# A four-layer graph network: in layers 2 and 3 one tile of source rows per body of 56 is fetched by SyncE row by row

**Profiler page.** How to read it: one execution, slowest core, us unless ns; L and a number is a source line. 1 busy time by engine, 2 the same in 40 slices (tenths; PEclk the granted TensorE clock), 3 DMA queues, 4 the chain that set the end, 5 groups by cost and what they waited for, 6 DMA issues and landing times.

```text
span 8505.0 us, 173107 instructions
## 1 busy us (share of the span) xinstructions
PE 6168.8 (73%) x30588; PEld 5053.8 (59%) x30588; DVE 3947.1 (46%) x16287; ACT 1726.9 (20%) x5910; POOL 6144.8 (72%) x6457
## 2 busy tenths in 40 slices
PE   4577777777766666666656666666668999999999
PEld 2466666666655555555544444444446888888887
DVE  5677777777643333333333333333333444444444
ACT  0333333333320000000000011000111222222222
POOL 2477777777467777777767777777776777777776
PEclk9999999999965555555555555555555555555555
DMA  2222222222232222222222222222222222222222
GB/s 69 59 68 68 68 68 68 68 68 68 60 85 63 64 63 63 63 64 63 63 59 70 70 70 70 70 70 70 70 70 71 79 79 80 79 79 79 79 79 70
DMA packets 553273, 592.26 MB, mean 70 GB/s; under 512 B 251074, under 2 KB 436408, under 8 KB 552601
## 3 DMA queue, kind: packets, MB, share of 16 engines
q0 software_dynamic: 206336, 422.99, 18.2%
q1 hardware_dynamic: 249304, 117.10, 5.5%
q10 hardware_dynamic: 96960, 46.41, 2.1%
HBM read 524.46 MB, written 61.32 MB: 69 GB/s over the span
## 4 chain that ended last, share of the span: by engine, by line
POOL 39%; PE 29%; issue 18%; DVE 7%; DMA 3%; DVEq 2%; SPq 1%; ACT 1%; POOLq 1%; ACTq 0%
POOL ring L980 39%; PE bank L1356 29%; DMA ring<-h_table,idx 2%; SPq L993 1%; DVEq L292 1%; DVE U L558 1%; DVE U L557 1%; DMA U<-u_table 0%; DMA u_table<-CD 0%; POOLq L274 0%; DVE U L583 0%; DVE U L494 0%; DVE U L581 0%; DVEq L358 0%; ACT R L1250 0%
## 5 line engine op out<-in xcount | busy, mean ns | idle before, releaser
L980 POOL DMA_INDIRECT ring<-h_table,idx x4836 | 4612.1, 954 | 1813.9 <-issue 1671.0
L1356 PE MATMUL bank<-S,ring 128*128 128x32 f32 x12920 | 3082.9, 403 | 529.3 <-DMA ring<-h_table,idx 411.7
L1356 PEld LDWEIGHTS bank<-S,ring 128*128 128x128 f32 x12920 | 2876.7, 327 | 858.7 <-issue 798.7
L980 POOL DMA_INDIRECT ring<-a_table,idx x1612 | 1531.6, 950 | 514.2 <-issue 506.9
L1276 ACT ACTIVATE U<-U,eps_c 64x1 f32<-64x1 f32 x606 | 178.4, 294 | 3570.5 <-DVE U L808 3545.9
L1356 PE MATMUL bank<-S,CD 64*128 64x128 f32 x3224 | 834.9, 438 | 10.6 <-DMA S<-b_table 8.9
L1356 PE MATMUL bank<-S,ones 128*1 128x32 f32 x3224 | 235.7, 237 | 743.4 <-DMA ring<-h_table,idx 639.9
L1356 PEld LDWEIGHTS bank<-S,CD 64*128 64x128 f32 x3224 | 716.7, 324 | 90.4 <-issue 77.5
L1212 ACT ACTIVATE U<-U 128x139 f32<-128x139 f32 x1624 | 496.2, 307 | 829.3 <-DVE U L558 829.0
L1356 PEld LDWEIGHTS bank<-S,ones 128*1 128x1 f32 x3224 | 173.8, 101 | 786.3 <-issue 786.1
L505 DVE TENSOR_TENSOR S<-iota,dloc 128x128 f32<-128x128 f32 (+1 forms) x1615 | 469.1, 291 | 348.5 <-issue 333.4
(11 more groups left out here) (215 smaller groups left out, 6724.4 us busy)
## 6 DMA issues: line engine op xcount, KB each, us to landing
ring<-h_table,idx POOLq DMA_INDIRECT x4836
CD<-in_ea_rows SPq DMA_DIRECT2D x403, 64.0 KB
ring<-a_table,idx POOLq DMA_INDIRECT x1612
U<-u_table SPq DMA_DIRECT2D x1218, 8.7 KB
xh_table<-U ACTq DMA_DIRECT2D x202, 64.0 KB
U<-xh_table SPq DMA_DIRECT2D x202, 64.0 KB
U<-in_ea_cols SPq DMA_DIRECT2D x58, 154.0 KB
ea_rows<-in_ea_cols SPq DMA_DIRECT2D x58, 154.0 KB
```

The source lines that it names most:

```text
L980: g.indirect_dma_start(out=ring[:, c, j, :], out_offset=None, in_=tables[l][:, :], in_offset=bass.IndirectOffsetOnAxis(ap=idx[:, p, k:k + ...
L1356: return nc.tensor.matmul(to, l_, r_, start=start, stop=stop)
```

**Timings so far.**

- time, median of 3: 8507.73 us (8506.19 to 8510.06)
- profiled execution: time, span: 8506.95 us, 8505.0 us
- GpSimd busy: 6144.8 us, 72% of the span
- TensorE matmuls busy: 6168.8 us, 73% of the span
- share of the chain that ended last: GpSimd 39%, TensorE 29%, issue 18%
- in 2600 to 3500 us (layer 2): GpSimd 680.6 us busy, TensorE 546.5 us, granted clock 0.50
- in 4400 to 5300 us (layer 3): GpSimd 678.6 us busy, TensorE 562.1 us, granted clock 0.50
- indirect DMAs of l = 1, 2, 3: 4836 (1612 in each), 954 ns busy each

**Computes.**

```
edge_index = jnp.stack([src, dst])
h = jnp.maximum(_layernorm(x), 0.0);  x = x + _L0_gnn_ref(h, edge_index, edge_attr_10, ...)   # attention
h = jnp.maximum(_layernorm(x), 0.0);  x = x + _L1_gnn_ref(h, ..., src, dst)
h = jnp.maximum(_layernorm(x), 0.0);  x = x + _L2_gnn_ref(h, edge_index, edge_weight, ...)
h = jnp.maximum(_layernorm(x), 0.0);  x = x + _L3_gnn_ref(h, ..., edge_attr_32, edge_index)
# layer 2 (l = 1)
agg = segment_sum(feat[src], dst)
return feat @ W_self + b_self + agg / max(deg, 1)[:, None] @ W_neigh
# layer 3 (l = 2)
msgs = x[src] * edge_attr[:, None]
features = 0.95 * segment_sum(msgs, dst)
feature = (x + 2 * features) / 2 + 0.05 * x
return feature @ W + b
```

**Modification.** In layers 2 and 3 the last tile of group 9 of each body is left out of GpSimd's gathers. SyncE loads that tile's 128 indices into one partition, reads 18 or 19 of them at a time into registers, and issues one DMA for each row, 128 in a body. They are issued in seven parts, with a window load ahead of each. The first part waits until TensorE has used that place of the ring one body earlier. TensorE waits for all 128 rows before group 9. The counts that others wait for on the group's gathers go down accordingly. A part's addresses are read with `values_load_multi_w_load_instructions`, with bounds 0 and N - 1.

```diff
+ROWS, RC, RJ = (1, 2), 9, 3
...
+        row_i = sb("row_i", [1, P], i32)
...
+        def landed(l, c, i, last=0):
+
+            each = [TB - (k in ROWS and c == RC) for k in range(LAYERS)]
+            tiles = sum(each[:l]) * (FULL + (c < REST)) + each[l] * (i + (1 - last))
+            return 16 * tiles
...
                     for j in range(TB):
+                        if l in ROWS and (c, j) == (RC, RJ):
+                            continue
                         k = (c % PIECE) * TB + j
                         g.indirect_dma_start(
...
+                def row_indices(n):
+
+                    with nc.allow_non_contiguous_dma(reason="a tile's indices to one partition"):
+                        load(row_i[0:1, :], d["src_cols"][:, bass.ds((n * BODY + RC) * TB + RJ, 1)].rearrange("p a -> a p"), row_idx)
+
+                def fetch(l, i, part):
+
+                    at = range(part * P // SLOTS, (part + 1) * P // SLOTS)
+                    if part == 0:
+                        eng.wait_ge(row_idx, 16 * ((l - ROWS[0]) * IT + i + 1))
+                        eng.wait_ge(mm[l], after(i * BODY + RC - BODY + 1))
+                    eng.sem_inc(s_junk["loads"], 1)
+                    _, regs = nc.values_load_multi_w_load_instructions(row_i[0:1, at.start:at.stop], engines=(eng.engine,), min_val=0, max_val=N - 1)
+                    for r, reg in zip(at, regs):
+                        load(ring[r:r + 1, RC, RJ, :], tables[l][bass.ds(reg, 1), :], rows_landed[l])
+
+                def indices12(l, i, p):
+                    load_idx(l, i, p)
+                    if l == 2:
+                        if not (isinstance(i, int) and i == 0):
+                            eng.wait_ge(onehot[2], after((2 * i + p - 1) * PIECE))
+                        load(wr[:, p, :], d["weight_cols"][:, bass.ds((2 * i + p) * ST, ST)], wt_in[p])
+
+                def layer12(l, i, ks, following):
+                    first = isinstance(i, int) and i == 0
+                    for slot in range(SLOTS):
+                        if slot % 5 == 0 and not first:
+                            indices12(l, i, slot // 5)
+                        if FEW_ and slot < ks:
                             rows_in(l, i * SLOTS + slot, slot)
+                        fetch(l, i, slot)
+                    if following:
+                        row_indices(i + 1)
...
                 def messages(l):
                     def one(i, c):
                         if has(i, c, 0):
-                            when(gathered[c], 16 * TB * uses(l, c, i), eng, "pe")
+                            when(gathered[c], landed(l, c, i), eng, "pe")
+                            if l in ROWS and c == RC:
+                                when(rows_landed[l], 16 * P * (i + 1), eng, "pe")
                             sums(l, i, c, onehot[l], ring, S, (lambda j: (ones[:, 0:1], S)) if l == 1 else None)
```

More of the change, by code:

```diff
@@ L251, in program @@
         gathered = [sem(f"gathered{b}") for b in range(BODY)]
+        row_idx, rows_landed = sem("row_idx"), {l: sem(f"rows_landed{l}") for l in ROWS}
         ea_in = [sem(f"ea_in{k}") for k in range(2)]
@@ L923, in layer3 @@
                     if has(i, c, 0):
-                        eng.wait_ge(gathered[c], 16 * TB * uses(3, c, i))
+                        eng.wait_ge(gathered[c], landed(3, c, i))
                         eng.wait_ge(pre, after(n + 1))
@@ L1023, in load_idx @@
                     for c in range(p * PIECE, (p + 1) * PIECE):
-                        eng.wait_ge(gathered[c], 16 * TB * (uses(l, c, i) - 1))
+                        eng.wait_ge(gathered[c], landed(l, c, i, 1))
                 load(idx[:, p, :], d["src_cols"][:, bass.ds((2 * i + p) * ST, ST)], idx_ready[p])
@@ L1129, in layer12 @@
                             rows_in(l, i * SLOTS + slot, slot)
+                        fetch(l, i, slot)
+                    if following:
+                        row_indices(i + 1)
                 for l in (1, 2):
-                    layer12(l, 0, 0)
-                    if l == 2:
+                    if l == 1:
+                        row_indices(0)
+                        eng.wait_ge(h_stored, 16 * (1 + len(CHUNKS)))
+                    else:
+                        for p in range(2):
+                            indices12(2, 0, p)
@@ L1134, in run @@
                         eng.wait_ge(tables_ready, 1)
-                    if FEW_:
-                        for slot in range(SLOTS):
-                            rows_in(l, slot, slot)
+                    layer12(l, 0, SLOTS, True)
                     with eng.Fori(1, FULL) as i:
-                        layer12(l, i, SLOTS)
-                    layer12(l, FULL, FN_FEW - FULL * SLOTS)
+                        layer12(l, i, SLOTS, True)
+                    layer12(l, FULL, FN_FEW - FULL * SLOTS, False)
```

**Estimate beforehand.** The prediction took SyncE's queue as the new bottleneck: 82 us of rows, 7 of window loads, 1 of index loads and 3 for the ring make 93 us a body instead of 70, 1310 us longer; it predicted 9800 us, range 8600 to 10650.

**Effect.** Run time went up by 40.8%.

| | before | after |
|---|---|---|
| time | 8508.9 us (8506.19 to 8510.69) | 11978.24 us (11974.57 to 11979.13) |
| span of the profiled execution | 8505.0 us | 11972.8 us |
| GpSimd busy | 6144.8 us | 6084.7 us |
| TensorE matmuls busy | 6168.8 us | 6155.7 us |

The ratio of the times is 1.408 (95% interval 1.405 to 1.410): the kernel is 3469 us slower. No busy time grew; what was added runs in SyncE's queue, which is not counted as busy. This is the page after the change: busy times, the chain that ended last, the gathers and the matmuls.

The account below looks back on a forecast made before the run.

Parts of the forecast that it names:

- GpSimd sets the pace before: Layers 2 and 3: a gather starts every 1.25 us, 70 us a body; leaving out 58 gathers gains 72 us at most.
- SyncE cannot keep up: Layers 2 and 3: SyncE becomes the bottleneck, 93 us a body instead of 70; slower by over 0.2% had chance 0.85.
- the price of a row: SyncE's queue: 0.36 us to issue, 0.20 to load the index, 0.08 to check it; 0.64 us a row, 82 a body.
- The window loads and the rest: SyncE's queue, per body: window loads between parts 7 us, index loads 1 us, closing through the ring about 3 us.
- the ring to close: Between bodies: rows land, TensorE uses group 9, only then the next body's first part starts; about 3 us.
- The way to the other side: One instruction reads 18 registers cheaply, with short checks: 0.42 us a row, SyncE fits under GpSimd's 69 us, 8436 us; faster 0.13.
- cheap loads with full checks: SyncE's rows with cheap register loads but full checks: 0.48 us a row, 73 us a body, near 8700 us.
- worst case: SyncE's rows with nothing overlapped: 0.75 us a row, 107 us a body, near 10600 us.

**Why the prediction was right in its direction and wrong in its size.**

**The main cause.** In layers 2 and 3 the time of SyncE's own queue for 128 rows and seven window loads, 129 us a body, took the place of GpSimd's 70 us, and 58 bodies of 60 us more are the 3469 us that the kernel lost (8509 to 11978 us). Taking work from SyncE's queue alone brought the time down by just that work: without the bounds checks 10077 us (33 us a body), with register loads that are 13.7 us shorter 11169 us (13.8 us a body), and with one index read, checked and addressed per part instead of one per row 8535 us. The queue's waits for other engines come to 16 us from 2600 to 9700 us. Giving GpSimd its indices earlier, with the same work on SyncE, left 11976 us.

**GpSimd sets the pace before, and the gain is at most 72 us.** Right. With the tile left out and no rows fetched the kernel took 8443 us, 73 us less than before, and a body 68.6 us.

**SyncE cannot keep up, and the kernel gets slower.** Right; slower had a chance of 0.85. The time of 9800 us and the upper end of 10650 us were far too low.

**The step that failed: the price of a row, and most of all of its bounds check.** The prediction gave a row 0.64 us: 0.36 to issue, 0.20 to load its index, 0.08 for its check. Measured: 0.40 to issue, 0.17 to load (21.8 us for 128), 0.26 for the check.
- The check was put at 0.08 us; taking it away gave back 33 us a body, 0.26 us a row, 23 us a body more than forecast. The number came from a row of the trace before, register operations with 57/108/159 ns as minimum, median and maximum. There were 394 of them for 197 loads, so it mixed two kinds: one of 63 ns ahead of the load, for the address, and one of 152 ns behind it, the check. The median belonged to neither. Looked at one by one in the trace before, the check had its 152 ns. It was also lowered from 0.12 to 0.08 us for latency that many loads would share; over 128 rows the register operation alone is 147 ns nearly every time. The gaps around the instructions, 0.09 us a check, were left out.
- The issue of a row was 0.40 instead of 0.36 us, 5 us a body.
- The load was right on average, by luck: five loads took 0.20 us a register and two 0.08.

**The window loads and the rest.** The prediction gave 11 us: 7 for the window loads, 1 for the index loads, 3 for the ring to close. What 129 us leave after 22 of loads, 33 of checks and 51 of issues is 23 us. From a part's last row to the load of the next part's registers 2.2 us pass (5021.30 to 5023.51 us in the trace after), twice the 1 us assumed, and from the last row of one body to the first load of the next 6.7 us (5096.2 to 5102.8), where the prediction had 5 (1 for a window load, 1 for the index loads, 3 for the ring). With the small gaps between load, checks and rows that is 12 us a body too little. In the 6.7 us two paths lie side by side. In SyncE's queue 2.4 us pass idle between the branch at the end of the loop over the bodies and the next instruction; this pause stands in every body, 2.4 to 2.7 us, and the prediction had no term for it (with no rows fetched it is 0.13 us in layer 2 and 0.25 us in layer 3). In the ring, the last row, issued from 5095.92 us, lands and TensorE works until 5102.74 us, 6.8 us instead of the 3 us assumed. SyncE did not wait for it: that wait comes to 0.6 us from 2600 to 9700 us.

Together: 23 + 5 + 12 - 4 (for the loads) = 36 us, from the 93 us of the prediction to 129.

**The way to the other side.** The case in which one instruction reads all registers cheaply was given 8436 us. The cheap load exists: 20 registers in 1.21 us. It is not enough: with it the kernel took 11169 us, where the prediction had given cheap loads with full checks 0.48 us a row and about 8700 us. Even with no load, check or address operation of its own for each row, the kernel took 8535 us, 20 us above the kernel before on that chip (8516 us). That is 93 us over the kernel without rows: GpSimd waited 25 and 11 us once each early in layer 2 (before its gathers at 2468.6 and 2513.9 us), layer 3 started 31 us later (first gather at 4405.9 instead of 4374.8 us), and the bodies of layer 3 took 71 instead of 69 us.

**What the worst case missed.** "Nothing overlapped" was 0.75 us a row. It still had the check at the mixed median. The measured row is 0.83 us and the surroundings of a body's rows 23 us instead of 11; a worst case made of the same underestimated terms was no bound.

The Trainium skill, Runtime: NRT & Kernel Launch, section "Instruction fetch mechanics", puts the load of a sequencer's register at about 200 ns each, even in bulk; it speaks of registers loaded from HBM, and the ones here come from SBUF. The five loads of a body here that began at an index that is no multiple of four agree (3.68 us for 18, 0.20 each); those that began at a multiple of four do not (1.42 us for 18, 0.08 each, and 1.21 us for 20, 0.06 each, where all parts began so), and there the measurement decides.

**What to carry to other kernels.**

Work moved to a queue that looks idle cost here what its instructions cost one after another: before moving it, add up every instruction of one unit (index load, check, assertion, address operation, issue, and the gaps between them) and compare the sum with the time the slow engine needs for the same unit. Here a tile cost GpSimd 1.25 us and SyncE 106 us, so that one tile in 56 was too many. Where a row of a profile counts twice as many instructions as there are uses, its median mixes two kinds; take them apart before one is priced. And an engine's wait that names a load is not yet a cause: when the load was moved, the same wait came back under TensorE's name.

**What the runs showed of the hardware that was not expected.**

- A load of many registers from SBUF depends on where the first value lies. Starting at rows 0 and 36 of the index tile, 18 registers took 1.42 and 1.48 us; starting at 18, 54, 73, 91 and 109, 18 or 19 took 3.68 to 3.96 us; with starts at multiples of four only, 20 took 1.21 us and 16 took 0.99 us (medians). With 18 registers the start alone makes the difference; which starts are short beyond 0 and 36 was not separated from the lengths, which became multiples of four in the same run.
- The bounds check of a value from a register is a register operation of 147 ns and an assertion of 18 ns, with gaps 0.26 us, longer than the 0.225 us in which SyncE issued the DMA of a 512-byte row.
- Row DMAs of a part from one register went out every 0.33 us, from 18 registers every 0.40 us.
- With the 128 row DMAs in the loop over the bodies, 2.4 to 2.7 us passed at each turn between SyncE's branch and its next instruction; in the kernel with no rows fetched it was 0.13 to 0.28 us. In each of the changed kernel's 52 pauses the trace has packets of the instruction queue, 8192 bytes each, and at the turns of the loop without rows in one of 54; in the whole kernel this queue had 642 packets before and 1088 after. That SyncE waits for these packets is suggested by this and was not tested by itself.
